# Integer softmax: the product of quotient and step on GpSimd in place of ScalarE

**Trace summary.** How to read it: one execution, slowest core, us unless ns; L and a number is a source line. 1 busy time by engine, 2 the same in 40 slices (tenths; PEclk the granted TensorE clock), 3 DMA queues, 4 the chain that set the end, 5 groups by cost and what they waited for, 6 DMA issues and landing times. The chain is left out here.

```text
span 5443.5 us, 83475 instructions
## 1 busy us (share of the span) xinstructions
PE 3901.3 (72%) x24647; PEld 2815.6 (52%) x24648; DVE 2762.3 (51%) x5780; ACT 1865.2 (34%) x3654; POOL 668.9 (12%) x666
## 2 busy tenths in 40 slices
PE   3997888678888348888883039999699995008950
PEld 2665555423333225555552039999588884007950
DVE  3666888879999655555552002222244444501222
ACT  1112222178888324444441025555111110004530
POOL 1000000000000000000000640000223230040014
PEclk9996555555555559888886569999799997558985
DMA  3111111010111121111113321111111112121124
GB/s 121 45 45 35 35 35 35 28 34 30 30 35 30 55 71 50 57 57 57 57 49 100 83 69 50 50 51 49 43 46 47 46 47 97 8 72 52 50 77 133
DMA packets 316548, 293.67 MB, mean 54 GB/s; under 512 B 149565, under 2 KB 286089, under 8 KB 314954
## 3 DMA queue, kind: packets, MB, share of 16 engines
q1 hardware_dynamic: 272202, 236.15, 15.0%
q0 software_dynamic: 36864, 37.31, 2.6%
q10 hardware_dynamic: 7424, 19.51, 1.0%
HBM read 156.73 MB, written 135.33 MB: 54 GB/s over the span
## 5 line engine op out<-in xcount | busy, mean ns | idle before, releaser
L2305 DVE COPY experts_w1s<-weights_w 128x1158 f32 x202 | 154.6, 765 | 626.0 <-ACT experts_gT L2275 423.0
L2238 PE MATMUL experts_ps_o<-weights_w,experts_gT 128*128 x2424 | 447.6, 335 | 0.0
L2275 ACT ACTIVATE experts_gT<-experts_ps_h,experts_w1s 128x128 f32<-128x128 f32 x1212 | 335.3, 375 | 288.6 <-PE experts_ps_h L2229 288.6
L2268 ACT ACTIVATE experts_xT<-experts_ps_x,weights_gb 128x128 f32<-128x128 f32 x404 | 163.3, 454 | 749.8 <-PE experts_ps_x L2215 749.8
L2214 PE MATMUL experts_ps_x<-kept_ident,experts_x 128*128 128x128 f32 x202 | 57.6, 285 | 498.2 <-DMA experts_x<-slotted 496.1
L1894 DVE TENSOR_REDUCE fattn_top<-fattn_ps_s 125x4 f32<-125x1000 f32 x192 | 230.5, 1200 | 337.3 <-PE fattn_ps_s L1617 337.2
L2238 PEld LDWEIGHTS experts_ps_o<-weights_w,experts_gT 128*128 128x128 f32 x2424 | 388.3, 190 | 24.4
L2310 DVE TENSOR_TENSOR experts_out<-experts_ps_o,weights_b 128x192 f32<-128x192 f32 x202 | 72.3, 358 | 549.2 <-PE experts_ps_o L2238 549.2
L1781 ACT ACTIVATE fattn_pT<-fattn_ps_t 125x1000 f32<-125x1000 f32 x192 | 193.1, 1006 | 388.6 <-issue 156.3
L1617 PE MATMUL fattn_ps_s<-fattn_kT,fattn_qT 32*125 32x250 f32 x1536 | 243.3, 439 | 101.4 <-ACT fattn_pT L1781 89.4
L2479 PE MATMUL mem_ps_o<-mem_vo,mem_sT 125*125 125x192 f32 x1536 | 315.0, 341 | 0.0
(11 more groups left out here) (379 smaller groups left out, 8347.2 us busy)
## 6 DMA issues: line engine op xcount, KB each, us to landing
experts_x<-slotted SPq DMA_DIRECT2D x202, 96.0 KB, 1.9
slot_out<-experts_out SPq DMA_DIRECT2D x202, 96.0 KB, 1.6
slotted<-tok_zeros ACTq DMA_DIRECT2D x12, 1056.0 KB, 15.2
qk<-quant_qk SPq DMA_DIRECT2D x32, 375.0 KB
isoft_qk<-qk SPq DMA_DIRECT2D x32, 375.0 KB
hxl<-fattn_ax SPq DMA_DIRECT2D x32, 375.0 KB
fattn_cx<-hxl SPq DMA_DIRECT2D x32, 375.0 KB
weights_w<-in_w SPq DMA_DIRECT2D x16, 579.0 KB, 12.3
```

Of the source, the lines that this page charges most:

```text
L2238: last = nc.tensor.matmul(ps_o[:, r.u, 0:D], gT[:, r.u, i, :], w2[:, bass.ds(e, 1), i, :].squeeze(1), start=(i == 0), stop=(i == HC - 1))
L2275: last = nc.scalar.activation(gT[:, r.u, i, :], ps_h[:, r.u, i % 2, at:at + SLOTS], ACT.Gelu, bias=w1s[:, r.u, W1_BIAS + i:W1_BIAS + i + 1])
```

**Starting point.**

| | us |
|---|---|
| median of 3 runs | 5443.35 (5443.04 to 5455.36) |
| profiled execution, its own time | 5445.3 |
| its span in the trace | 5443.5 |

**Task.**

```python
def int_softmax(x, scale):
    a, b, c = EXP_COEF                       # N_EXP = 30, LN2 = 0.6931...
    x_int = ste_round(x / scale)
    x_int = x_int - jnp.max(x_int, axis=-1, keepdims=True)
    x0_int = jnp.floor(-LN2 / scale)
    x_int = jnp.maximum(x_int, N_EXP * x0_int)
    qexp = jnp.floor(x_int / x0_int)
    r = x_int - x0_int * qexp
    b_int = jnp.floor(b / a / scale)
    c_int = jnp.floor(c / a / (scale * scale))
    p_int = r * (r + b_int) + c_int
    e = p_int * jnp.exp2(-qexp) * (a * scale * scale)
    return e / jnp.sum(e, axis=-1, keepdims=True)
```

**Modification.**

`multiply` moves from ScalarE to GpSimd: one `tensor_scalar` (times the step, plus zero) in place of an `activation`. On ScalarE it stood between the integers of one pair and the square of another; on GpSimd the six products of a row follow the row's cast. The waits are the same two, on the quotient and on the remainder that last read the buffer. Nothing else changes.

```diff
-            def multiply(r, p):
-                act.wait_ge(k_done, number(r, p) + 1)
-                act.wait_ge(rem_ready, number(r, p) + 1)
-                nc.scalar.activation(kn[0:TR, p % 2], k[0:TR, p % 2], ACT.Copy, scale=par(keep, "n_step", TR)).then_inc(kn_done, 1)
-
...
-                    for f, lag in ((multiply, 1), (square, 3)):
+                    for f, lag in ((square, 3),):
...
             def last(r):
-                multiply(r, PAIRS - 1)
                 for p in range(PAIRS - 3, PAIRS):
...
-            rows(pool, prepare)
+            def multiply(r, p):
+                pool.wait_ge(k_done, r.b * PAIRS + (p + 1))
+                pool.sem_inc(passed, 1)
+                pool.wait_ge(rem_ready, r.b * PAIRS + (p + 1))
+                pool.sem_inc(passed, 1)
+                nc.gpsimd.tensor_scalar(kn[0:TR, p % 2], k[0:TR, p % 2], par(keep, "n_step", TR), 0.0, ALU.mult, ALU.add)\
+                    .then_inc(kn_done, 1)
+
+            def work(r):
+                prepare(r)
+                for p in range(PAIRS):
+                    multiply(r, p)
+
+            rows(pool, work)
```

**Predicted.** The prediction took VectorE to set the pace in the integer softmax. Between sums of 115 and 178 us over 192 pairs it took +150 us, less a few us of idle time absorbed: 5590 us, range 5490 to 5730 us.

**Outcome.** The kernel now needs 2.4% more time.

The changed kernel takes 5577.56 us (median of 4 runs, 5574.78 to 5584.22) against 5443.19 us for the kernel before (now the median of 4 runs): a ratio of 1.0245, 95% interval 1.0226 to 1.0264, or 134 us more. The profiled execution has a span of 5582.0 us.

What follows compares the result with a forecast made beforehand.

Steps and rivals of the forecast that it cites:

- That VectorE sets the pace and ScalarE's relief is worth little: Integer softmax: VectorE busy 647.91 of 676.00 us; ScalarE loses a third of its work per pair, which doesn't end the pair.
- idle time that would be filled: Integer softmax: at most about 28 us of VectorE idle time to win; the forecast took off a few us.
- That GpSimd's new work would hold VectorE: Integer softmax: GpSimd's product disturbs VectorE, a cost of about +150 us; chance of slower 0.85.
- GpSimd's latency hidden behind other pairs: Integer softmax: GpSimd's latency should stay hidden as long as one product stays below the 3.06 us pitch.
- The term per pair: Integer softmax: VectorE's loss to each pair's 1000-element product, between 0.60 and 0.93 us.
- The lower one: VectorE's loss scaled by elements from GpSimd's casts (0.23 us for 384): 0.60 us a pair, 115 us in all.
- the upper one: VectorE stands still for an operation about as long as GpSimd's 1000-element fill, 0.93 us: 178 us in all.
- The number of pairs: Integer softmax: the loss per pair was charged over 192 pairs.
- The strongest way to the other side: Integer softmax: products don't hold VectorE, ScalarE's slack fills most of 28 us: about 5420 us; chance of faster 0.07.

**Why the prediction was right about the direction and where its terms were off.**

The main cause: GpSimd's product reads SBUF beside VectorE's exponential, and whichever of the two starts second is held. With the product on GpSimd, the median exponential takes 2.095 us in place of 1.254; VectorE, which sets the pace, loses 107.5 us in the exponentials and 18.9 us in the differences, and the integer-softmax pass becomes 130 us longer, of 134 us in the medians.

**That VectorE sets the pace and ScalarE's relief is worth little: right.** With the product left out on every engine the kernel took 5451.19 us against 5445.31, ratio 1.0011 (1.0001 to 1.0021), though ScalarE had 161 us less to do in the same 676 us (600.86 less 439.49). The forecast took off a few microseconds for idle time that would be filled; there was no such gain.

**That GpSimd's new work would hold VectorE: right, and shown apart from everything else.** With a spare product on GpSimd that nobody reads, added to the kernel before, the time was 5575.54 us, the same as with the change (5577.56). So neither the later arrival of the product nor ScalarE's order is the main cause. The forecast also had GpSimd's latency hidden behind other pairs: so it was, but for the very first product, for which the remainder waited 5.9 us.

**The term per pair: mis-sized, and near the mark in part by luck.** The forecast took two bounds. The lower one, 0.60 us a pair, scaled up the slowing that GpSimd's once-per-row cast of the values already caused (0.23 us for 384 elements); the upper one, 0.93 us, was the length of a 1000-element fill. The forecast went between them, with nothing that pointed to the middle. A held exponential loses 0.84 us and a held difference 0.77 us, so the scaling of the casts was too low. The traces suggest why, though no run tests it: in the kernel before, the two casts start 0.48 us behind an exponential and take 1.45 us, where beside the normalisation they take 0.63 us, so that GpSimd bore much of that meeting. The upper bound was nearer for a wrong reason: with a fill of 1000 elements in place of the spare product the exponential kept its 1.25 us and the kernel took 5436.78 us, ratio 0.9987 (0.9977 to 0.9997). For the exponential the fill was no stand-in for the product, since it reads nothing.

**The number of pairs: too high.** The forecast charged all 192. In the trace of the changed kernel 160 operations are held: 128 exponentials, 29 differences, one quotient and two remainders. The other 32 hold nothing: 31, the sixth of every row but the first, run beside the normalisation of the row before, which takes its large operand from PSUM, and one is the very first, for which VectorE waits. As an estimate from these rows, the 160 holds add up to about 132 us; the casts, which moved behind the products and beside the normalisation too, give back about 7 us (0.23 us in each of some 30 rows), and the first wait adds 5.9 us: 131 us, against 130 measured for the pass. So the term per pair was too low, the count was too high and the casts' relief was left out, and these errors made up for each other in part: 5590 us forecast, 5577.56 measured.

**The strongest way to the other side, products that slip in without a hold at about 5420 us:** it happens only beside the normalisation, once a row.

The section "Who interferes with whom" of the Trainium skill's page SBUF — State Buffer says that a VectorE instruction with two SBUF inputs contends with a GpSimd instruction that reads SBUF, and not with one that only writes it. The traces agree for the exponential, which has two such inputs: 2.10 us beside a product, 1.25 us beside a fill. The same section says that the order of issue decides which of the two blocks. The traces agree here as well: with the exponential ahead by 0.01 us it was the product that took 2.13 us in place of 1.12.

The difference, which reads one large input, is a case of its own: it was held by a product (1.24 us in place of 0.47) and by a fill too (1.03 and 1.21 us).

**What to carry to other kernels.**

Moving an elementwise operation from ScalarE to GpSimd is not free when VectorE sets the pace: first look up what VectorE does at the moment when the new operation will start, and count the part of GpSimd's duration that holds it, 0.84 us for 1000 elements here. If it must go to GpSimd, look for a place like the row's normalisation here, beside which 31 products held nothing. An operation that only writes left the exponential alone, but not the difference, so what it falls beside has to be looked up as well. And price an engine's relief by leaving its work out: here 27% of ScalarE's work in the pass (161 of 601 us) was worth nothing.

**What the runs showed that was not expected.**

The hold went both ways, decided by 0.01 to 0.07 us of start: an exponential of 2.09 us beside a product of 1.12, or a product of 2.13 us beside an exponential of 1.25, with the next difference held for 0.77 us. The hold doubled with the elements (0.42 us for 500, 0.84 us for 1000), though the duration of GpSimd's operation did not: 0.70 us for 500 elements, 1.12 us for 1000. A fill of the same size, 1.07 us long, held no exponential, but two differences at the start of the pass.

The first product on GpSimd started late: at 1124.98 us, 7.2 us after its quotient had ended, where later ones follow by some 0.3 us. The first spare product came as late, 7.3 us after its quotient, and the first spare fill within 0.3 us. The cause stays open; it cost the remainder its one wait of 5.9 us.
